# Edge pass by source: groups of 256 edges, two a step, with the one-hots on GpSimd and the directions in PSUM

## The chip, the cores and the metric

The kernel runs on one core of a Trainium2 chip. The metric is the device time of one execution in microseconds (us). Below, the engines are named as the profile names them: PE is TensorE, DVE is VectorE, ACT is ScalarE, POOL is GpSimd, SP is SyncE. All arithmetic of the part in question is float32.

## The reference, cut to what matters

The program computes two message-passing layers on a graph with 12500 nodes and 200000 edges. The change touches the second layer, and of that only the last pass over the edges:

```
xs, xv = s[dst], v[dst]                       # features of the other node: 64 scalars, 32 vectors
rhat = edge_attr / |edge_attr|; sh1 = sqrt(3) * rhat
w = relu(edge_feature @ W_fc1) @ W_fc2        # w0..w4
out0a = w0 * xs;   out0b = w3 * (xv . sh1)
out1a = (w1 * xs) x sh1;   out1b = w2 * xv;   out1c = w4 * cross(xv, sh1)
agg = segment_sum([out0a, out0b, out1a, out1b, out1c], src) / 32
```

An earlier stage has already worked out a row of 325 numbers for each edge (a product `y` of w1 * xs, w4 * xv, the source node, the direction, w2 * xv, w0 * xs and the dot product) and has scattered these rows in DRAM in the order of their source node. What is left for the pass in question: the outer product of `y` with the direction, the cross product with the direction, and the sum over all edges of a node.

## The kernel before, in words

The 98 blocks of 128 nodes are each summed by matmuls with one-hot matrices. The rows lie sorted by source. `group_table` (line 478) cuts them into groups of at most `size` rows, none of which spans two blocks, and writes a table of four entries per group: first row, first node, a flag that is 0 where a new block starts, and the block to store to (0 if the group isn't the last of its block). `groups_of` (line 51) gives the number of groups that the loops run over: 488 groups of 512 (`G1`) before. The earlier passes by destination use 880 groups of 256 (`G`), two of them in one step, so 440 steps.

The pass is `edges_gnn1` (line 1963). One step handles one group: 512 rows, laid out as 128 partitions times `TILES` = 4. The engines run loops of their own, unrolled by `UNROLL` = 4, and meet at semaphores:

- SP (line 1990) waits until the matmuls of the step four back are done (a row buffer is free), loads the four table entries of the group into registers (`load_ints`, line 56: one TENSOR_LOAD), issues one DMA of 512 rows (line 2004), waits until the sum of the step `LATE1` = 6 back is there, and issues the store of that sum (line 1996). The store has a condition: only the last group of a block is stored, the others issue and move nothing. `settle` (line 146) is a semaphore increment after a wait.
- ACT (line 2018) writes `y` times the direction into the row: 12 ACTIVATE instructions a step.
- DVE (line 2029) computes each row's node number in its block (`local`, line 2051), four products of w4 * xv with parts of the direction (`left` and `right`, lines 2053 to 2056), the one-hot matrix (`hot`, line 2062, 128x512), the cross product as their difference (line 2065), and adds the matmul result of two steps back to the running sum (`add_group`, line 2041).
- PE (line 2072) multiplies, for each of the 4 tiles, the one-hot matrix with the row of 384 columns (line 2083). A float32 matmul stands in the trace as two instructions.
- POOL does nothing in this pass (`idle`).

Four row buffers (`U`), two one-hot buffers and four PSUM banks for the sums decouple the engines. The pass begins and ends with a barrier of all engines. Its neighbours are `to_source_order` (which scatters the rows) and `after_gnn1`.

The same two-groups-a-step form of SP's loop is already used in the pass by destination (`edges_gnn0`, line 1367): there SP loads eight table entries at once, issues two loads for each half (lines 1424 and 1425) and two conditional stores (line 1410).

## Time and profile before

| | us |
|---|---|
| median of three runs | 7882.81 (7875.97 to 7886.57) |
| the profiled execution | 7880.1 |
| its span, first to last instruction | 7878.5 |
| the pass by destination in it | 1223 to 3530 |
| the pass by source in it (`edges_gnn1`) | 6290 to 7686 |
| the stage after it | 7686 to 7879 |

Over the whole span PE is busy for 7207.1 us (91%), DVE for 6373.6 us (81%), ACT for 4839.5 us (61%), POOL for 3682.5 us (47%). These shares mix stages with different limits. Barriers separate the stages, so the time of the program is the sum of the times of its stages, and the change has to be priced in the stage that it touches. SP does no arithmetic. In the views it appears as `SPq`: register loads, register arithmetic and DMA issues, none of which count as busy time of an engine.

### The profile page before, as it was taken

What the parts mean: (1) busy time and instruction counts of PE and PEld (TensorE: products, weight loads), DVE (VectorE), ACT (ScalarE), POOL (GpSimd) and SP (SyncE); (2) the same over time, 40 slices, a digit from 0 to 9 for tenths busy, and PEclk for the clock granted to TensorE, in tenths of its full rate; (3) what the DMA queues carried; (4) which work ended last, traced back from release to release, by engine and by line L of the source; (5) the groups of instructions that cost most, each with busy time, mean ns of one, the idle gap of its engine ahead of it and who ended that gap; (6) DMA issues with size and microseconds to landing.
All of it is one profiled execution on the core that took longest, in us unless ns stands there. A gap on an engine that the chain in (4) does not pass through costs nothing. (4 is left out here: it accounts for less than half of the span.)

```text
span 7878.5 us, 175527 instructions
## 1 busy us (share of the span) xinstructions
PE 7207.1 (91%) x30300; PEld 4702.9 (60%) x30300; DVE 6373.6 (81%) x17116; ACT 4839.5 (61%) x19030; POOL 3682.5 (47%) x4034
## 2 busy tenths in 40 slices
PE   5885598999999999989989999999999799999997
PEld 1110134555555555558878888888888655555556
DVE  6998587888888888864457777777777699999994
ACT  0496125777777777753335555555555499999993
POOL 0000136777777777742247777777777600000002
PEclk9999999999999999985579999999999899999999
DMA  0002222333333333383346666666665378888878
GB/s 16 4 0 94 55 75 64 75 77 79 80 82 83 86 86 88 89 62 118 117 138 191 190 188 188 184 184 185 179 183 175 91 243 250 248 252 250 252 239 269
DMA packets 1133117, 1085.58 MB, mean 138 GB/s; under 512 B 419394, under 2 KB 1040742, under 8 KB 1132350
## 3 DMA queue, kind: packets, MB, share of 16 engines
q1 hardware_dynamic: 938958, 630.55, 29.9%
q0 software_dynamic: 194096, 454.39, 19.6%
q14 instruction: 49, 0.40, 0.0%
q8 instruction: 14, 0.23, 0.0%
HBM read 724.70 MB, written 622.82 MB: 171 GB/s over the span
## 5 line engine op out<-in xcount | busy, mean ns | idle before, releaser
L1452 POOL DMA_INDIRECT edge_gath<-x,edge_src x1760 | 1700.9, 966 | 603.3 <-issue 542.8
L1955 POOL DMA_INDIRECT rows_by_source<-route_row,route_at x1760 | 1712.5, 973 | 574.1 <-issue 493.8
L2083 PE MATMUL edge_a<-edge_row,edge_hot 128*128 128x384 f32 x3904 | 1332.7, 494 | 93.2 <-ACT edge_row L2024 88.2
L2024 ACT ACTIVATE edge_row<-edge_row 128x32 f32<-128x32 f32 x5856 | 1272.8, 308 | 149.8 <-DMA edge_row<-rows_by_source 145.1
L1590 PE MATMUL edge_a<-edge_msg,edge_hot 128*128 128x384 f32 x3520 | 1265.4, 503 | 0.7 <-DVE edge_acc L1527 0.7
L2083 PEld LDWEIGHTS edge_a<-edge_row,edge_hot 128*128 128x128 f32 x3904 | 703.5, 189 | 721.9 <-issue 273.7
L1590 PEld LDWEIGHTS edge_a<-edge_msg,edge_hot 128*128 128x128 f32 x3520 | 637.9, 191 | 702.1 <-issue 349.8
L1483 ACT ACTIVATE edge_msg<-edge_ws,edge_ids 128x64 f32<-128x64 f32 x3520 | 882.5, 336 | 0.0
L1351 POOL DMA_DIRECT2D out<-node_out x98 | 52.9, 540 | 1533.4 <-DVE node_out L1289 1531.7
L1907 PE MATMUL route_w<-all_fc,route_hid 128*128 128x224 f32 x3520 | 744.2, 354 | 0.4
L1606 PEld LDWEIGHTS edge_w<-all_fc,edge_hid 100*128 100x128 f32 x3520 | 601.5, 191 | 149.4 <-ACT edge_hid L1491 35.4
L1606 PE MATMUL edge_w<-all_fc,edge_hid 100*128 100x192 f32 x3520 | 652.1, 328 | 25.0 <-ACT edge_hid L1491 24.9
L1907 PEld LDWEIGHTS route_w<-all_fc,route_hid 128*128 128x128 f32 x3520 | 632.2, 190 | 12.2 <-issue 12.2
L1472 ACT ACTIVATE edge_scaled<-edge_gath,edge_ids 128x160 f32<-128x160 f32 x1760 | 609.1, 418 | 2.1 <-DMA edge_gath<-x,edge_src 2.1
L1491 ACT ACTIVATE edge_hid<-edge_h 100x512 f32<-100x512 f32 x440 | 262.7, 597 | 528.8 <-PE edge_h L1600 528.7
L1884 PE MATMUL route_n<-route_node,route_hotT 128*128 128x160 f32 x3520 | 585.4, 309 | 0.0
L1527 DVE SCALAR_TENSOR_TENSOR edge_acc<-edge_acc,all_table,edge_a 128x384 f32<-128x384 f32 x880 | 536.4, 610 | 13.8 <-PE edge_a L1590 7.8
L1771 ACT ACTIVATE route_hid<-route_f 128x256 f32<-128x256 f32 x440 | 169.2, 384 | 578.0 <-PE route_f L1871 562.5
L1778 ACT COPY route_near<-route_n 128x640 f32<-128x640 f32 x440 | 304.9, 693 | 353.2 <-PE route_n L1884 341.3
L1600 PE MATMUL edge_h<-edge_eT,all_fc 10*100 10x512 f32 x880 | 488.8, 635 | 21.3 <-DMA edge_eT<-in_ea10T 21.3
L1742 DVE TENSOR_TENSOR route_w1x<-route_w,route_near 128x256 f32<-128x256 f32 x440 | 186.9, 425 | 397.2 <-PE route_w L1907 397.1
L1884 PEld LDWEIGHTS route_n<-route_node,route_hotT 128*128 128x128 f32 x3520 | 490.5, 190 | 28.8 <-issue 0.4
(283 smaller groups left out, 13496.0 us busy)
## 6 DMA issues: line engine op xcount, KB each, us to landing
edge_row<-rows_by_source SPq DMA_DIRECT2D x488, 650.0 KB
agg<-edge_acc SPq DMA_DIRECT2D x1368, 192.0 KB
route_node<-mixed SPq DMA_DIRECT2D x880, 80.0 KB
route_feat<-in_feat SPq DMA_DIRECT2D x880, 64.0 KB
node_agg<-agg SPq DMA_DIRECT2D x196, 192.0 KB
edge_gath<-x,edge_src POOLq DMA_INDIRECT x1760
rows_by_source<-route_row,route_at POOLq DMA_INDIRECT x1760
mixed<-node_mixed POOLq DMA_DIRECT2D x98, 176.0 KB
```

The lines of the kernel that those rows point to most:

```text
L1452: pool.indirect_dma_start(out=gath[u % SLOTS][:, j, :], out_offset=None, in_=x1, in_offset=bass.IndirectOffsetOnAxis(ap=src[u][:, j:j + 1] ...
L1472: last_ = nc.scalar.activation(gsc[u % 2][:, j, :], gath[u % SLOTS][:, j, :], ACT.Copy, scale=ids[u][:, j, R_EA:R_EA + 1])
L1483: last_ = nc.scalar.activation(msg[u % 2][:, j, 96 * (c + 1):96 * (c + 1) + MS], ws[u % 2][:, j, :], ACT.Copy, scale=ids[u][:, j, R_EA + 1 ...
L1527: nc.vector.scalar_tensor_tensor(acc[at][:, h, :], prev, table[:, 2, bass.ds(i * 2 + h, 1)], aps[h][:, 0:AGG0], ALU.mult, ALU.add).then_in ...
L1590: last_ = nc.tensor.matmul(aps[h][:, 0:AGG0], hot[v][:, 2 * h + j, :], msg[v][:, 2 * h + j, :], start=j == 0, stop=j == 1)
L1600: nc.tensor.matmul(hps[0:H0, :], Wn["fc1_0"][0:ATTR0, :], eT[u][:, :], start=True, stop=True).then_inc(fc1, 1)
L1606: last_ = nc.tensor.matmul(wps[v][:, j * W_STRIDE:j * W_STRIDE + WN0], hid[0:H0, j * P:(j + 1) * P], Wn["fc2_0"][0:H0, :], start=True, sto ...
L1884: last_ = nc.tensor.matmul(nps[:, j * W_STRIDE:j * W_STRIDE + D], hotT[v][:, j * P:(j + 1) * P], node[u][:, j // 2, :], start=True, stop=True)
L1907: last_ = nc.tensor.matmul(wps[:, j * W_STRIDE:j * W_STRIDE + WN1], hid[v][:, (j // 2) * P:(j // 2 + 1) * P], Wn["fc2_1"][:, (j % 2) * WN1 ...
L1955: pool.indirect_dma_start(out=rows_b, out_offset=bass.IndirectOffsetOnAxis(ap=at[u][:, j:j + 1], axis=0), in_=row[u][:, j, :], in_offset=N ...
L2024: last_ = nc.scalar.activation(triple(u, YSH)[:, j, c, :], row[u][:, j, B_Y:B_Y + MV], ACT.Copy, scale=direction(u, c, c + 1)[:, j, :])
L2083: last_ = nc.tensor.matmul(aps[u][:, 0:AGG1], hot[v][:, j, :], row[u][:, j, B_W2V:WIDE], start=j == 0, stop=j == TILES - 1)
```

## The change

- `G1` goes from 512 to 256 rows. The number of groups becomes 880, and `edges_gnn1` runs 440 steps with two groups each: the same 512 rows a step, as two halves.
- SP: one load of eight table entries a step, two row DMAs of 256 rows, two conditional stores; `LATE1` is 5 steps.
- POOL now makes the one-hots: four `tensor_scalar` (is_equal) instructions of 128x128 a step.
- PE gets a fifth matmul a step, `take_tail`: identity times the columns source and direction of all four tiles (20 columns) into the PSUM tile `tail`, one step ahead, before the four large ones. DVE reads node number and direction there, and writes `left` into PSUM too.
- DVE loses the one-hot and gets a second `add_group` a step, for PE now ends a sum after every two tiles.

The core of the diff:

```diff
-G, G1 = 2 * P, 4 * P
+G, G1 = 2 * P, 2 * P
-LATE0, LATE1 = 6, 6
+LATE0, LATE1 = 6, 5
...
-                found = load_ints(nc, mybir.EngineType.SP, ints[0:1, bass.ds(i, 1), :].rearrange("o g w -> o (g w)"), limits)
-                sp.dma_start(row[u][:, :, 0:ROW_B], group_rows(rows_b, found[0], G1)).then_inc(in_[u], 16)
+                found = load_ints(nc, mybir.EngineType.SP, ints[0:1, bass.ds(i * 2, 2), :].rearrange("o g w -> o (g w)"), limits * 2)
+                for h in range(2):
+                    sp.dma_start(row[u][:, 2 * h:2 * h + 2, 0:ROW_B], group_rows(rows_b, found[4 * h], G1)).then_inc(in_[u], 16)
                 if not before(i, LATE1):
-                    sp.wait_ge(acc_ready, i - LATE1 + 1)
+                    sp.wait_ge(acc_ready, (i - LATE1) * 2 + 2)
                     settle(sp, C)
-                    store((u - LATE1) % U, found[3])
+                    for h in range(2):
+                        store((u - LATE1) % U, h, found[4 * h + 3])
...
+        @block.gpsimd
+        def _(pool):
+            def step(i, u, k):
+                v = u % 2
+                pool.wait_ge(local_ready, i + 1)
+                if not before(i, 2):
+                    pool.wait_ge(summed, i * 2 - 2)
+                settle(pool, C)
+                for j in range(TILES):
+                    last_ = nc.gpsimd.tensor_scalar(hot[v][:, j, :], C["node_ramp"][:, :], local[v][:, j:j + 1], None, ALU.is_equal)
+                last_.then_inc(hot_ready, 1)
...
-                nc.vector.tensor_tensor(left[v][:, :, 0:2, :], wv[:, :, 1:3, :], bcast(direction(u, 2, 4), 3, MV), ALU.mult)
+                nc.vector.tensor_tensor(left[:, :, 0:2, :], wv[:, :, 1:3, :], bcast(direction(2, 4), 3, MV), ALU.mult)
...
-                nc.vector.tensor_tensor(hot[v][:, :, :], bcast(C["node_ramp"][:, :], 1, TILES), bcast(local[v][:, :], 2, P),
-                                        ALU.is_equal).then_inc(hot_ready, 1)
+                if not before(i, 2):
+                    add_group(*shifted(i, u, k, -2), 0)
                 dve.wait_ge(halves_ready, i + 1)
-                nc.vector.tensor_tensor(triple(u, CROSS), left[v][:, :, :, :], right[v][:, :, :, :], ALU.subtract).then_inc(crossed, 1)
-                if not before(i, 2):
-                    add_group(*shifted(i, u, k, -2))
+                nc.vector.tensor_tensor(triple(u, CROSS), left, right[v][:, :, :, :], ALU.subtract).then_inc(crossed, 1)
+                if not before(i, 2):
+                    add_group(*shifted(i, u, k, -2), 1)
...
+            def take_tail(i, u, k):
+                v = u % 2
+                pe.wait_ge(in_[u], k * 32 + 32)
+                if not before(i, 2):
+                    pe.wait_ge(crossed, i - 1)
+                settle(pe, C)
+                nc.tensor.matmul(tail_ps[v][:, 0:TILES * TAIL], C["ident"][:, :], row[u][:, :, B_SRC:B_SRC + TAIL],
+                                 start=True, stop=True).then_inc(tail_ready, 1)
+
             def step(i, u, k):
                 v = u % 2
+                if not (isinstance(i, int) and i >= n - 1):
+                    take_tail(*shifted(i, u, k, 1))
                 pe.wait_ge(hot_ready, i + 1)
                 pe.wait_ge(crossed, i + 1)
                 pe.wait_ge(spread_ready, i + 1)
-                for j in range(TILES):
-                    last_ = nc.tensor.matmul(aps[u][:, 0:AGG1], hot[v][:, j, :], row[u][:, j, B_W2V:WIDE],
-                                             start=j == 0, stop=j == TILES - 1)
-                last_.then_inc(summed, 1)
+                for h in range(2):
+                    if not before(i, 2):
+                        pe.wait_ge(acc_ready, (i - 2) * 2 + h + 1)
+                    for j in range(2):
+                        last_ = nc.tensor.matmul(aps[2 * v + h][:, 0:AGG1], hot[v][:, 2 * h + j, :], row[u][:, 2 * h + j, B_W2V:WIDE],
+                                                 start=j == 0, stop=j == 1)
+                    last_.then_inc(summed, 1)
...
-    ng1 = groups_of(n_edges, nb, G1, LONG_UNROLL)
+    ng1 = groups_of(n_edges, nb, G1, 2 * LONG_UNROLL)
```

## Rows read from the trace of the kernel before

**Rows 1.** Busy time by stretch: us, PE, PEld, DVE, ACT, POOL, granted clock, DMA share, GB/s
```profile
6290.00:7686.00 1396.00, 1332.72 (x3904) 703.48 (x3904) 1350.56 (x3905) 1272.75 (x5856) 0.00 (x0) 1.00 0.82 247
```

**Rows 2.** Groups by line in 6290:7690: busy us, mean ns, idle before and releasers
```profile
L2083 PE MATMUL edge_a<-edge_row,edge_hot 128*128 128x384 f32 x3904 | 1332.7, 494 | 93.2 <-ACT edge_row L2024 88.2 <-DVE edge_acc L2041 0.9 <-issue 0.8
L2024 ACT ACTIVATE edge_row<-edge_row 128x32 f32<-128x32 f32 x5856 | 1272.8, 308 | 149.8 <-DMA edge_row<-rows_by_source 145.1
L2062 DVE TENSOR_TENSOR edge_hot<-all_node_ramp,edge_local 128x512 f32<-128x512 f32 x488 | 337.8, 692 | 1.6 <-PE edge_a L2083 1.6
L2041 DVE SCALAR_TENSOR_TENSOR edge_acc<-edge_acc,all_table,edge_a 128x384 f32<-128x384 f32 x488 | 300.3, 615 | 1.9 <-PE edge_a L2083 1.8
...
L2053 DVE TENSOR_TENSOR edge_left<-edge_row 128x256 f32<-128x256 f32 x488 | 207.3, 425 | 0.0
```

**Rows 3.** Timeline of DVE over one step: start us, duration us, instruction
```profile
6899.48 0.61 DVE L2041 SCALAR_TENSOR_TENSOR edge_acc<-edge_acc,all_table,edge_a 128x384 f32<-128x384 f32 x1
6900.00 0.16 DVE L2051 TENSOR_TENSOR edge_local<-edge_row,all_table 128x4 f32<-128x4 f32 x1
...
6901.15 0.69 DVE L2062 TENSOR_TENSOR edge_hot<-all_node_ramp,edge_local 128x512 f32<-128x512 f32 x1
6901.75 0.56 DVE L2065 TENSOR_TENSOR edge_row<-edge_left,edge_right 128x384 f32<-128x384 f32 x1
6902.22 0.61 DVE L2041 SCALAR_TENSOR_TENSOR edge_acc<-edge_acc,all_table,edge_a 128x384 f32<-128x384 f32 x1
```

**Rows 4.** SP's waits, in 6300:7680 and in 1300:3500: total us, times, longest
```profile
SPq L149 <- PE edge_a L2083: 375.4, 457, 8.3
...
SPq L149 <- DVE edge_acc L1527: 369.8, 416, 4.7
```

**Rows 5.** SP's table loads in 6300:7680, 1300:3500, 4100:6200: ns min/median/max, starts
```profile
L58 SPq TENSOR_LOAD <-all_ints x487: 263/302/750, 6303.6 to 7678.3; - x163
...
L58 SPq TENSOR_LOAD <-all_ints x424: 683/693/975, 1300.2 to 3496.2; - x142
...
L58 SPq TENSOR_LOAD <-all_ints x411: 521/526/916, 4100.8 to 6195.9; - x137
```

**Rows 6.** SP's DMA issues by source line: ns min/median/max, first and last start
```profile
L2004 SPq DMA_DIRECT2D edge_row<-rows_by_source x488: 542/567/697, 6291.4 to 7673.1; - x163
...
L1424 SPq DMA_DIRECT2D edge_ids<-records x880: 342/354/1927, 1223.7 to 3498.2; - x176
...
L1425 SPq DMA_DIRECT2D edge_eT<-in_ea10T x880: 307/363/2468, 1224.3 to 3498.7; - x176
...
L1410 SPq DMA_DIRECT2D agg<-edge_acc x880: 73/96/367, 1252.7 to 3529.3; - x176
```

**Rows 7.** Timeline of SP in the pass by destination: start us, duration us
```profile
2404.01 0.37 SPq L1424 DMA_DIRECT2D edge_ids<-records  x1
2404.56 0.37 SPq L1425 DMA_DIRECT2D edge_eT<-in_ea10T  x1
...
2407.04 0.54 SPq L1410 DMA_DIRECT2D agg<-edge_acc  x2
```

**Rows 8.** Timeline of DVE over the two group tables, 880 then 488 groups
```profile
784.23 0.21 DVE L520 TENSOR_SCALAR groups_dst_up<-all_count 128x98 int32<-128x98 f32 x1 [7.68 <-PEq L90]
...
835.27 0.91 DVE L548 CAST all_ints<-groups_dst_wide 1x868 int32<-1x868 f32 x1
...
837.15 0.21 DVE L520 TENSOR_SCALAR groups_src_up<-all_count 128x98 int32<-128x98 f32 x1 [0.97 <-PEq L90]
...
876.66 0.57 DVE L548 CAST all_ints<-groups_src_wide 1x482 int32<-1x482 f32 x1
```

**Rows 9.** Groups by line elsewhere: the nearest to the operations that are added
```profile
L169 POOL TENSOR_SCALAR_AFFINE_SELECT all_ident<-all_ident 128x128 f32<-128x128 f32 x1 | 0.3, 283 | 0.1
...
L1916 PE MATMUL route_x<-all_outv,route_yT 128*128 128x64 f32 x1760 | 243.9, 261 | 0.6 <-ACT route_yT L1802 0.6
...
L1742 DVE TENSOR_TENSOR route_w1x<-route_w,route_near 128x256 f32<-128x256 f32 x440 | 186.9, 425 | 397.2 <-PE route_w L1907 397.1
```

More of the change, by code:

```diff
@@ L1972, in edges_gnn1 @@
         local = [a.sb(f"local{i}", [P, TILES]) for i in range(2)]
-        left = [a.sb(f"left{i}", [P, TILES, 3, MV]) for i in range(2)]
         right = [a.sb(f"right{i}", [P, TILES, 3, MV]) for i in range(2)]
-        acc = [a.sb(f"acc{i}", [P, AGG1]) for i in range(U)]
-        aps = [a.ps(f"a{i}") for i in range(U)]
+        acc = [a.sb(f"acc{i}", [P, 2, AGG1]) for i in range(U)]
+        aps = [a.ps(f"a{i}") for i in range(4)]
+        tail_ps, left_ps = [a.ps(f"tail{i}") for i in range(2)], [a.ps(f"left{i}") for i in range(2)]
         in_ = [a.sem(f"in{i}") for i in range(U)]
         acc_out = [a.sem(f"acc_out{i}") for i in range(U)]
-        local_ready, hot_ready, spread_ready, halves_ready, crossed, summed, acc_ready, zeroed = (
-            a.sem(s) for s in ("local_ready", "hot_ready", "spread_ready", "halves_ready", "crossed", "summed", "acc_ready", "zeroed"))
+        tail_ready, local_ready, hot_ready, spread_ready, halves_ready, crossed, summed, acc_ready, zeroed = (
+            a.sem(s) for s in ("tail_ready", "local_ready", "hot_ready", "spread_ready", "halves_ready", "crossed", "summed",
+                               "acc_ready", "zeroed"))
         block = ctx.enter_context(nc.Block())
-        idle(C, block.gpsimd)
-        def direction(u, lo, hi):
-            return row[u][:, :, B_SH + lo:B_SH + hi]
         def triple(u, lo):
@@ L2054, in step @@
-                nc.vector.tensor_tensor(right[v][:, :, 1:3, :], wv[:, :, 0:2, :], bcast(direction(u, 2, 4), 3, MV), ALU.mult)
-                nc.vector.tensor_tensor(left[v][:, :, 2, :], wv[:, :, 0, :], bcast(direction(u, 1, 2)[:, :, 0], 2, MV), ALU.mult)
-                nc.vector.tensor_tensor(right[v][:, :, 0, :], wv[:, :, 2, :], bcast(direction(u, 1, 2)[:, :, 0], 2, MV), ALU.mult)\
+                left = left_ps[v][:, 0:TILES * 96].rearrange("p (j c f) -> p j c f", j=TILES, c=3)
+                tail = tail_ps[v][:, 0:TILES * TAIL].rearrange("p (j w) -> p j w", j=TILES)
@@ new lines, in direction @@
+                def direction(lo, hi):
+                    return tail[:, :, 1 + lo:1 + hi]
+                dve.wait_ge(tail_ready, i + 1)
+                if not before(i, 2):
+                    dve.wait_ge(hot_ready, i - 1)
+                nc.vector.tensor_tensor(local[v][:, :].rearrange("p (h j) -> p h j", h=2),
+                                        tail[:, :, 0].rearrange("p (h j) -> p h j", h=2),
+                                        bcast(table[:, 1, bass.ds(i * 2, 2)], 2, 2), ALU.subtract).then_inc(local_ready, 1)
@@ L2078, in step @@
                 pe.wait_ge(spread_ready, i + 1)
-                if not before(i, U):
-                    pe.wait_ge(acc_ready, i - (U - 1))
-                for j in range(TILES):
-                    last_ = nc.tensor.matmul(aps[u][:, 0:AGG1], hot[v][:, j, :], row[u][:, j, B_W2V:WIDE],
-                                             start=j == 0, stop=j == TILES - 1)
-                last_.then_inc(summed, 1)
-            loop_pairs(pe, n, step, peel=1, step=U)
+                for h in range(2):
+                    if not before(i, 2):
[4 more added lines that the diff above has]
+                    last_.then_inc(summed, 1)
+            take_tail(0, 0, 0)
+            loop_pairs(pe, n - U, step, peel=1, step=U)
+            for i in range(n - U, n):
+                step(i, i % U, i // U)
 def program(nc, n_nodes, n_edges, A, Wd, out):
@@ L2134, in program @@
             turn_attributes(nc, C, attr0_a, turned_a, cols)
-        for i, name, size, m, behind in ((0, "dst", G, ng, 2 * LATE0), (1, "src", G1, ng1, LATE1)):
+        for i, name, size, m, behind in ((0, "dst", G, ng, 2 * LATE0), (1, "src", G1, ng1, 2 * LATE1)):
             group_table(nc, C, f"groups_{name}", counts[1 - i], nb, n_edges, size, m, behind, meta[i], tables[i], ints[i])
```

52 lines of the change are left out of this document (27 added, 25 removed).

## The prediction

> **What bounds the kernel now.** I read the busy time by stretch first. Barriers separate the stages, so only the pass by source and the table ahead of it can change. In this pass PE is busy for 1333 of 1396 us, DVE for 1351, ACT for 1273, the DMA engines for 0.82 of it [rows 1]: four resources within reach of each other. The groups by line then say which one is first. PE's idle time is mostly a wait for ACT and ACT's a wait for the rows from DRAM; DVE waits for next to nothing [rows 2]. The timeline gives the step of DVE: add to add 6902.22 - 6899.48 = 2.74 us without a gap [rows 3]. The mean step is (7673.1 - 6291.4)/487 = 2.837 us by the first and last start of its row DMA [rows 6]. So DVE's 2.74 us is the floor, and some 0.1 us a step is lost where rows land late.
>
> The view that decides is that of SP's waits, for SP shows no busy time. In 6300 to 7680 (1380/2.837 = 486 steps) it waits for 375.4 us [rows 4], with another 2.2 us behind it: 0.777 us a step. So SP works (1380 - 377.6)/486 = 2.06 us a step: a table load of 0.302 [rows 5], a row issue of 0.567 [rows 6], the store, and register work around them. It is serial, and its slack is 0.78 us.
>
> **The change part by part.**
>
> Number of steps: 98 + 200000/256 = 879, up to a multiple of 16: 880 groups, 440 steps instead of 488. At an unchanged step this would be worth 48 x 2.837 = 136 us. Each engine then does 512 rows a step as before.
>
> DVE: the one-hot goes, from start to start 6901.75 - 6901.15 = 0.60 us; one more add comes, 6900.00 - 6899.48 = 0.52 us [rows 3]. 2.74 - 0.60 + 0.52 = 2.66 us. No row shows DVE writing a large tile to PSUM or multiplying by a broadcast from there. Bounds for an instruction: +0 (a 128x256 product of which one input lies in PSUM takes 425 ns [rows 9], the same from SBUF 425 [rows 2]) and +0.06 (the add, with a PSUM input, takes 615 [rows 2], the cross product on the same 384 elements 0.56 [rows 3]). Below nothing I exclude: the element counts stay. Six instructions get a PSUM operand (node numbers, four products, the difference): 2.66 to 3.0 us; I take 2.7, by the row of the like shape.
>
> At this place the Trainium skill bears on the case: its page "Perfetto Trace Analysis", section "Optimizing Scalar/DVE Operations", puts DVE's access overhead at about 60 ns on SBUF and 125 ns on PSUM. By that DVE would come to an estimated 2.66 + 6 x 0.065 = 3.05 us a step, against 2.7 by the row. Either lies under the step of SP below, so the sum stays.
>
> PE: eight instructions of 1332.7/3904 = 0.341 us busy [rows 2] are 2.73 us with stretching; the fifth matmul (two instructions) costs between nothing, hidden, and 2 x 243.9/1760 = 0.28 us, by a 128x64 one [rows 9]. 2.7 to 3.0 us; I take 2.85. Its activity stays near the present one, so I price no change of clock (1.00 in the pass [rows 1]).
>
> ACT: 12 instructions, 1272.8/488 = 2.61 us a step [rows 2]. Unchanged.
>
> POOL: four one-hots of 128x128. The nearest row is a select of the same size, 283 ns [rows 9]: 1.13 us a step. The upper bound I set at four times that, 4.5 us, for it is another operation, with a pointer operand. I take 1.2 us. That is hidden: the one-hot is wanted when the cross product is ready, about 2.2 us after `local` in DVE's order; at 0.5 us an instruction it would begin to show, at 0.8 it would set the step.
>
> SP, the dear part. Terms of a step after:
> - table load of eight entries instead of four. The other two loops load eight: 0.693 and 0.526 us, against 0.302 [rows 5]. +0.22 to +0.39. I take +0.25, as the loop that also loads 0.302 here shows no sign of what slows the 0.693.
> - two row issues instead of one. An issue of 512 rows takes 0.567; issues of 128 pieces take 0.354 [rows 6]. For 256 rows the bounds are 0.342 (the least issue of 128 pieces) and 0.567; a straight line gives 0.43, I take 0.45, for here the pieces are long. Around each issue lie 2404.56 - 2404.01 - 0.37 = 0.18 us of register work [rows 7]. So +2 x 0.45 - 0.567 + 0.18 = +0.51 (bounds +0.30 and +0.75).
> - a second conditional store: two take 0.54 from the start of the first to the end of the second [rows 7], one alone 0.096 [rows 6]: +0.45 us, taken or not.
>
> Sum: 2.06 + 0.25 + 0.51 + 0.45 = 3.27 us, bounds 3.03 and 3.65. The pass by destination checks it, as its SP already runs this form: (2200 - 369.8)/424 = 4.32 us of work a step [rows 4, 5]. Without its two loads of attributes, 2 x (0.363 + 0.18), 3.23 are left; with two row issues of 0.45 in place of 0.354, +0.19; with the faster table load, -0.14: 3.28 us. I take 3.28.
>
> That is longer than every engine's step (2.7, 2.85, 2.61, 1.2), so what was hidden by 0.78 us of waiting decides: SP's slack is used up and its work sets the step. Behind its row issue wait ACT, PE's tail and DVE; behind its wait for the sum, only its own stores and the next load.
>
> The stage: 439 steps between first and last row load x 3.28 = 1440; the first five have no store, -5 (two stores of 0.45 each, and a wait); from the last row load to the end of the pass 14 us (before: 7673.1 to 7686 [rows 1, 6], now a second issue and store more). Together 1449, against 7686 - 6291.4 = 1394.6 before: +54 us.
>
> The table: it has 880 entries now, like the first. The first takes 835.27 + 0.91 - 784.23 = 51.9 us, the second 876.66 + 0.57 - 837.15 = 40.1 [rows 8]: +12 us, on the path.
>
> Sum: +54 + 12 = +66 on the profiled 7880.1 us (span 7878.5 plus 1.6) = 7946; the median of the runs lies 2.7 us above that, so 7949. Put as a formula, the change is 439 x step - 1374 us; it is nothing at a step of 3.13 us.
>
> The page "DMA: Bandwidth & Descriptors" of the Trainium skill, section "Latency and other measured facts", gives a floor of about 600 ns for a register load from memory. The trace goes below it (0.302 and 0.526 [rows 5]). By the page the load would be the estimated 0.60 instead of 0.55: 22 us more.
>
> **The rivals.**
>
> *Faster: SP is not the bound.* If the stores or issues overlap more than their rows elsewhere let one think, the step is that of PE, 2.85 us: 439 x 2.85 - 1374 = -123, so 7760. For it: today's step is set by the engines with SP at 73%. Against it: the lower bounds of all three SP terms together still make 3.03. At these lower bounds (3.03 to 3.16) SP sets the step and the result lies between 7839 and 7896: faster or the same.
>
> *Much slower: GpSimd sets the step.* It decides from 0.82 us an instruction. At 1.1 us (four times the select) a step takes 4.5 us: +600, so 8480. For it: no row shows a comparison on POOL. Against it: the select, same size and engine, took 283 ns.
>
> *Slower by coupling.* PE's tail matmul waits for the next step's rows in front of this step's matmuls, so that late rows now stop PE at once; before, only ACT and DVE met them. Rows already land late often (ACT waits 145 us for them [rows 2]). If that comes on top of SP's step, 3.5 us: +163, so 8045.
>
> *The change doesn't do what it says.* If DVE and POOL block each other, DVE's step grows by up to POOL's 1.13 to 3.83 us: 439 x 3.83 - 1374 = +307, 8190. Every DVE instruction has one input in PSUM, which speaks against it.
>
> **How the numbers follow.** SP sets the step and it comes out at 3.16 us or more (with the coupling): 0.72, likeliest at 3.28 = 7949. SP at its lower bounds: 0.10. Engines set the step: 0.12. GpSimd or blocking: 0.06. The likeliest case's own range is 3.16 to 3.6 us: 7896 to 8090. The whole range takes in the lower bounds of SP's terms and most of the coupling: 7800 to 8100. A measurement of this kernel can tell about 0.2% (16 us) from no change, that is a step of 3.09 to 3.17. Faster: 0.12 + 0.06 of the lower bounds = 0.18; same: their other 0.04 and 0.02 of the main case = 0.06; slower: 0.70 + 0.06 = 0.76.
>
> **What would show it.** If I am right: SP's waits fall from 0.78 us a step to under 0.2; the two issues and two stores lie in a chain without gaps; DVE, PE and ACT all wait, in the end for the row DMA, and their busy shares in the pass fall to 80 to 87%; the step is 3.2 to 3.4 us; eight-entry loads take 0.53 to 0.69 and row issues 0.40 to 0.50; the table for 880 groups takes 52 us. I am wrong if SP still waits for PE by 0.3 us or more a step (then its terms were oversized or overlap), if POOL's instructions take over 0.5 us and PE waits for them, or if the step is under 3.1 us.

## The result and the profile after

The changed kernel takes 8109.5 us (median; 8103.2 to 8111.9) against 7879.4 for the one before, run beside it: a ratio of 1.029, 95% interval 1.0272 to 1.0308. It is slower by 230 us where 70 were forecast, and 9 us outside the range.

The profiled execution has a span of 8110.3 us, 231.8 more than before. Its rows in the pass by source, first the busy time of 6300 to 7900 (columns as in [rows 1]), then SP's waits in 6400 to 7880 (as in [rows 4]), the groups by line of 6310 to 7900 (as in [rows 2]), and SP's table loads and DMA issues by line (as in [rows 5, 6]):

```profile
6300.00:7900.00 1600.00, 1382.52 (x4355) 755.36 (x4355) 1188.24 (x3485) 1156.73 (x5235) 1031.66 (x1759) 0.99 0.64 194
...
SPq L149 <- PE edge_a L2116: 1.5, 1, 1.5
...
L2116 PE MATMUL edge_a<-edge_row,edge_hot 128*128 128x384 f32 x3481 | 1241.2, 499 | 3.5 <-POOL edge_hot L2041 1.1
L2026 ACT ACTIVATE edge_row<-edge_row 128x32 f32<-128x32 f32 x5235 | 1156.9, 308 | 448.7 <-DMA edge_row<-rows_by_source 448.5
L2041 POOL TENSOR_SCALAR edge_hot<-all_node_ramp,edge_local 128x128 f32<-128x128 f32 x1744 | 1017.0, 601 | 563.0 <-DVE edge_local L2073 563.0
...
L2076 DVE TENSOR_TENSOR edge_left<-edge_row,edge_tail 128x256 f32<-128x256 f32 x436 | 182.8, 419 | 0.0
...
L2101 PE MATMUL edge_tail<-edge_row,all_ident 128*128 128x20 f32 x874 | 160.2, 260 | 219.7 <-DMA edge_row<-rows_by_source 214.6 <-issue 0.7
...
L2073 DVE TENSOR_TENSOR edge_local<-edge_tail,all_table 128x4 f32<-128x4 f32 x436 | 70.7, 162 | 381.9 <-PE edge_tail L2101 381.7
...
L58 SPq TENSOR_LOAD <-all_ints x412: 525/530/1151, 6400.7 to 7876.6; - x138
...
L2003 SPq DMA_DIRECT2D edge_row<-rows_by_source x824: 542/558/582, 6401.5 to 7878.0; - x165
...
L1994 SPq DMA_DIRECT2D agg<-edge_acc x824: 79/84/352, 6403.4 to 7879.5; - x165
```

The second row is the one to read first. SP waited 375.4 us in this pass before [rows 4]; it now waits once, for 1.5 us. So SP's own list is the step. From there the wait can be followed down: ACT's and TensorE's idle time ends with the row DMA, the DMA is late because SP issued it late, DVE waits for TensorE's copy and POOL for DVE. All are idle for a quarter or more of this stretch, but TensorE (busy for 1382.5 of 1600 us).

By the first and last start of the row DMAs the step is 3.589 us, times 439. The time splits up so: the pass from its first to its last row DMA, 1575.7 us instead of 1381.7: +194. The first of them, at 6329.2 instead of 6291.4: +38. What follows the last is unchanged to a microsecond. Of the 38, 12 are the second group table, whose last cast ends at 888.36 after a start at 836.13, 52.2 us instead of 40.1 [rows 8]; it is the last of these two rows of DVE's timeline:

```profile
836.13 0.21 DVE L520 TENSOR_SCALAR groups_src_up<-all_count 128x98 int32<-128x98 f32 x1 [0.98 <-PEq L90]
...
887.44 0.92 DVE L548 CAST all_ints<-groups_src_wide 1x870 int32<-1x870 f32 x1
```

Another 20 are in the scatter stage ahead of the pass, which the change doesn't touch (2267.5 us from its first to its last indirect DMA instead of 2248.0); e8 below is about them. The last 6 lie further ahead, 5 of them in the pass by destination (from its first to its last gather 2289.5 us instead of 2284.3), and are not explained.

SP's timeline shows the chain (start, us, issues merged where they follow each other), first in the kernel before, then in the changed one:

```profile
6900.54 0.57 SPq L2004 DMA_DIRECT2D edge_row<-rows_by_source  x1
6901.60 0.09 SPq L1996 DMA_DIRECT2D agg<-edge_acc  x1
```

```profile
7002.13 1.31 SPq L2003 DMA_DIRECT2D edge_row<-rows_by_source  x2
7003.95 0.52 SPq L1994 DMA_DIRECT2D agg<-edge_acc  x2
7005.91 1.40 SPq L2003 DMA_DIRECT2D edge_row<-rows_by_source  x2
7007.83 0.52 SPq L1994 DMA_DIRECT2D agg<-edge_acc  x2
7009.35 1.30 SPq L2003 DMA_DIRECT2D edge_row<-rows_by_source  x2
```

Two issues take 1.3 us with the register work between them; one took 0.567 [rows 6]. Over 6400 to 7600 the mean from a step's first row issue to its first store is 1.07 us before and 1.84 after, and from there to the second store 0.46. The distances of 3.78 and 3.44 us between the pairs are a step with and one without the end of the loop, which stands after every fourth step: by position in the loop the steps take 3.53, 3.44, 3.46 and 3.93 us in the mean.

### The profile page after: what moved, and what is told of

Same layout as the page of the kernel before. It is cut to its first block and busy times, and to the rows that moved or that the text cites. A ratio compares the mean times of both kernels' runs of the same rounds, so it can differ in the third digit from the quotient of the medians.

```text
span 8110.3 us, 183897 instructions
## 1 busy us (share of the span) xinstructions
PE 7278.0 (90%) x30796; PEld 4769.6 (59%) x30796; DVE 6233.5 (77%) x16756; ACT 4731.9 (58%) x18454; POOL 4728.4 (58%) x5794
## 5 line engine op out<-in xcount | busy, mean ns | idle before, releaser
L1955 POOL DMA_INDIRECT rows_by_source<-route_row,route_at x1760 | 1731.9, 984 | 571.8 <-issue 521.2
L2026 ACT ACTIVATE edge_row<-edge_row 128x32 f32<-128x32 f32 x5280 | 1166.8, 308 | 450.6 <-DMA edge_row<-rows_by_source 450.5
L2041 POOL TENSOR_SCALAR edge_hot<-all_node_ramp,edge_local 128x128 f32<-128x128 f32 x1760 | 1026.3, 601 | 567.6 <-DVE edge_local L2073 567.6
L2116 PE MATMUL edge_a<-edge_row,edge_hot 128*128 128x384 f32 x3520 | 1254.8, 499 | 3.8 <-POOL edge_hot L2041 1.4
L2116 PEld LDWEIGHTS edge_a<-edge_row,edge_hot 128*128 128x128 f32 x3520 | 631.1, 189 | 390.3 <-DVE edge_acc L2058 4.6
L1527 DVE SCALAR_TENSOR_TENSOR edge_acc<-edge_acc,all_table,edge_a 128x384 f32<-128x384 f32 x880 | 535.7, 609 | 18.5 <-PE edge_a L1590 11.8
L2058 DVE SCALAR_TENSOR_TENSOR edge_acc<-edge_acc,all_table,edge_a 128x384 f32<-128x384 f32 x880 | 530.8, 603 | 1.2 <-PE edge_a L2116 0.9
```

The costliest lines, as they stand in the source:

```text
L1527: nc.vector.scalar_tensor_tensor(acc[at][:, h, :], prev, table[:, 2, bass.ds(i * 2 + h, 1)], aps[h][:, 0:AGG0], ALU.mult, ALU.add).then_in ...
L1955: pool.indirect_dma_start(out=rows_b, out_offset=bass.IndirectOffsetOnAxis(ap=at[u][:, j:j + 1], axis=0), in_=row[u][:, j, :], in_offset=N ...
L2026: last_ = nc.scalar.activation(triple(u, YSH)[:, j, c, :], row[u][:, j, B_Y:B_Y + MV], ACT.Copy, scale=row[u][:, j, B_SH + c:B_SH + c + 1])
L2041: last_ = nc.gpsimd.tensor_scalar(hot[v][:, j, :], C["node_ramp"][:, :], local[v][:, j:j + 1], None, ALU.is_equal)
L2116: last_ = nc.tensor.matmul(aps[2 * v + h][:, 0:AGG1], hot[v][:, 2 * h + j, :], row[u][:, 2 * h + j, B_W2V:WIDE], start=j == 0, stop=j == 1)
```

## The experiments

"Step" is always the distance from first to last row DMA over the number of steps. Ratios are to the kernel before, run beside the experiment, with 95% intervals. Rows of experiments are of 6400 to 7600 unless said otherwise.

### SP's terms taken away one at a time: e1, e2, e5

e1, one row issue a step:

```diff
-for h in range(2):
-    sp.dma_start(row[u][:, 2*h:2*h+2, 0:ROW_B], group_rows(rows_b, found[4*h], G1)).then_inc(in_[u], 16)
+sp.dma_start(row[u][:, :, 0:ROW_B], group_rows(rows_b, found[0], 2 * G1)).then_inc(in_[u], 16)
```

> The changed kernel with one row DMA of 512 rows a step in place of two of 256. It leaves out that the second half starts at its own place: it simply follows the first. Everything else stays, GpSimd's one-hots and the tail matmul too. Theory: SP's serial issue work sets the step of 3.59 us. One issue (0.56 us) and its register work (0.19 us) go, so the step falls to what the engines allow, about 2.9 us (tail, local and four one-hots of 0.60 us in series are 2.9): 8109 - 439 x 0.7 = about 7800, between 7770 and 7850. Rival 1, GpSimd's 4 x 0.60 us and the waits around them set the step: unchanged within 20 us. Rival 2, the landing of the rows sets it (row buffers come back too late): the same bytes in one piece, unchanged within 40 us.

Measured: 7886.2 us, ratio 0.9999 (0.9989 to 1.0009), step 3.076. One issue less is worth at least 0.51 us a step, 223 us in all, nearly the whole loss. It is "at least" since SP waits again, 92.9 us of 1200 or 0.24 a step: something else now sets the step, at 3.08 and not at the 2.9 expected, so that the time missed its band. With these waits taken off, SP's work is 2.84 us, 0.75 less than in the changed kernel.

e2, a table of four words a step (two first rows, two targets) in place of eight:

```diff
-found = load_ints(..., ints[0:1, bass.ds(i * 2, 2), :]..., limits * 2)
+found = load_ints(..., pairs[0:1, bass.ds(i, 1), :]..., [limits[0], limits[0], limits[3], limits[3]])
```

> The changed kernel with a table of four words for each pair of groups (two first rows, two store targets) in place of eight, so that SP loads four words a step. The result is the same in content. Theory: SP's load falls from a mean of 0.596 to the 0.346 us of the kernel before, all of it on the path: 439 x 0.25 = 110 us, to about 8000 (7980 to 8020), with 2 us more for making the table. Either rival: unchanged within 15 us.

Measured: 8002.5 us, ratio 1.0146 (1.0129 to 1.0163), step 3.332: -0.257 us, the forecast's +0.25 for the longer load to the hundredth. The load itself:

```profile
L58 SPq TENSOR_LOAD <-all_pairs x360: 301/307/890, 6401.7 to 7599.9; - x180
```

530 ns for eight words, 307 for four, as before [rows 5]; with the rare long ones the means are 598 and 341, and that is the 0.257. The Trainium skill ("DMA: Bandwidth & Descriptors", section "Latency and other measured facts") has a floor of about 600 ns for such a load; the medians of 530 and 307 both lie below it.

e5 adds to e2 that only one conditional store is issued, of the half that a register names:

```diff
-for h in range(2):
-    store((u - LATE1) % U, h, found[4 * h + 3])
+store((u - LATE1) % U, found[3], found[2])
```

> The changed kernel with a leaner SP list: four words a step (two first rows, one store target, which half) and a single conditional store, the half chosen by a register. It presumes that no pair of groups closes two blocks, which holds for these inputs. SP's work should be 3.33 - 0.45 = 2.88 us a step. Theory: below SP lies a second floor at 3.08 us, PE with the tail matmul in it (8 x 0.322 = 2.58 and 0.5 us for the tail, its two weight loads and the gap around them), which the run with one row issue already showed. So 7886 and some 3 us for making the table: 7875 to 7905. Rival: the 3.08 us of that run was SP's or the rows' own, and this one follows SP: 439 x 0.2 less, about 7800.

Measured: 7887.9 us, ratio 1.0007 (0.9998 to 1.0017), step 3.074, the same floor as e1's by another way. Rows of SP's waits and of TensorE's groups in e1, then in e5:

```profile
SPq L149 <- PE edge_a L2115: 92.9, 257, 1.4
...
L2115 PE MATMUL edge_a<-edge_row,edge_hot 128*128 128x384 f32 x3126 | 1110.3, 497 | 37.9 <-POOL edge_hot L2040 27.7
...
L2100 PE MATMUL edge_tail<-edge_row,all_ident 128*128 128x20 f32 x782 | 120.0, 231 | 2.9 <-DMA edge_row<-rows_by_source 2.2
```

```profile
SPq L149 <- PE edge_a L2125: 54.0, 191, 0.8
...
L2125 PE MATMUL edge_a<-edge_row,edge_hot 128*128 128x384 f32 x3129 | 1110.4, 497 | 37.3 <-POOL edge_hot L2050 26.8
...
L2110 PE MATMUL edge_tail<-edge_row,all_ident 128*128 128x20 f32 x782 | 119.7, 230 | 4.0 <-DMA edge_row<-rows_by_source 3.3 <-issue 0.2
```

TensorE is idle for 41 us of 1200 in both, and of that 27 us are waits for GpSimd's one-hots: the second floor is TensorE with its extra product, or the chain from this product over the local sources to the one-hots. h1 comes back to it.

### The two halves of the change apart: e3, e4

e3 keeps groups of 256 and gives VectorE its one-hots and SBUF directions back (no work for GpSimd, no extra product):

```diff
-nc.gpsimd.tensor_scalar(hot[v][:, j, :], C["node_ramp"][:, :], local[v][:, j:j + 1], None, ALU.is_equal)
+nc.vector.tensor_tensor(hot[v][:, :, :], bcast(C["node_ramp"][:, :], 1, TILES), bcast(local[v][:, :], 2, P), ALU.is_equal)
```

> Only the first part of the change: groups of 256, two a step, with the one-hots and directions on VectorE from SBUF as before (no work for GpSimd, no tail matmul). Theory: SP's list is that of the changed kernel, so the step stays at 3.59 us, although VectorE now has 2.74 + 0.52 = 3.26 us: about 8109, between 8080 and 8130. Rival 1 (GpSimd sets the step of the changed kernel): VectorE's 3.26 us would set it here, 8109 - 439 x 0.33 = 7965.

Measured: 8088.7 us, ratio 1.0256 (1.0239 to 1.0273), step 3.579. Groups of 256 by themselves make the step; the other edits hide behind SP to 0.01 us. Of the 21 us to the changed kernel, 20 are the scatter stage, which takes 2247.8 us here.

e4 is the reverse: groups of 512, with GpSimd's one-hots, TensorE's copy and directions in PSUM.

> Only the second part of the change: groups of 512, one a step, 488 steps as before, but with GpSimd's one-hots, the tail matmul and the directions in PSUM. SP's list is that of the kernel before (2.06 us a step), so it does not bind. Theory: VectorE drops to about 2.15 us, and the step is then that of PE (8 x 0.322 = 2.58 and the tail's 0.37 = 2.95 us) and of the chain tail, local, one-hots (2.9 us): 2.8 to 3.0 us, so 7879 - 18 to + 80, about 7910. Rival (GpSimd is the cause of the slowdown of the changed kernel): the step is 3.4 us or more, 8150 or above.

Measured: 8001.2 us, ratio 1.0148 (1.0131 to 1.0165), step 3.038 instead of 2.837, scatter stage 2267.6. Some 7910 was expected. So the second half of the change, which was to save time, costs 0.20 us a step by itself: it takes the one-hot's 0.60 us [rows 3] off VectorE and puts the extra product on TensorE.

### Who else pays for GpSimd's comparisons: e6, e7, h3, e8

e6 and e7 are e4 and e5 without the product; VectorE reads node numbers and directions from SBUF and keeps its halves there:

```diff
-nc.tensor.matmul(tail_ps[v][:, 0:TILES * TAIL], C["ident"][:, :], row[u][:, :, B_SRC:B_SRC + TAIL], ...)
-nc.vector.tensor_tensor(left_ps..., wv[:, :, 1:3, :], bcast(tail[:, :, 3:5], 3, MV), ALU.mult)
+nc.vector.tensor_tensor(left_sb..., wv[:, :, 1:3, :], bcast(row[u][:, :, B_SH + 2:B_SH + 4], 3, MV), ALU.mult)
```

> As the run with GpSimd's one-hots on groups of 512, but without the tail matmul: VectorE takes node numbers and directions from SBUF, and both its halves lie in SBUF. Theory that the tail on PE costs the 3.04 us: PE is back at 2.6 to 2.7, GpSimd at 2.4, VectorE at 2.15: step 2.75 to 2.85 and 20 us in the scatter stage, 7860 to 7910. Rival: VectorE's instructions with two SBUF inputs and GpSimd's, which read SBUF, shut each other out; then VectorE's 1.9 us and GpSimd's 2.34 us add up to 4.2 us or more a step: 7887 + 488 x 1.4 = 8570 or above. (The Trainium skill states this exclusion, in the page SBUF - State Buffer, section Who interferes with whom.)

> The lean SP list, groups of 256 two a step, and no tail matmul: VectorE reads from SBUF. If VectorE and GpSimd run side by side: SP's 2.88 us sets the step, 439 x (3.08 - 2.9) less than the lean run with tail, about 7810. If they shut each other out: 2.66 + 2.34 = 5.0 us a step, about 8700.

Measured: e6 8061.9 us, ratio 1.0226 (1.0209 to 1.0243), step 3.153; e7 7951.4 us, 1.0082 (1.0063 to 1.0101), step 3.218. Between the two theories, and the row says why; e4 first, then e6:

```profile
L2039 POOL TENSOR_SCALAR edge_hot<-all_node_ramp,edge_local 128x128 f32<-128x128 f32 x1583 | 923.2, 601 | 277.3 <-DVE edge_local L2067 277.3
...
L2069 DVE TENSOR_TENSOR edge_left<-edge_row,edge_tail 128x256 f32<-128x256 f32 x396 | 166.0, 419 | 0.0
```

```profile
L2038 POOL TENSOR_SCALAR edge_hot<-all_node_ramp,edge_local 128x128 f32<-128x128 f32 x1521 | 1146.5, 770 | 53.9 <-PE edge_a L2092 35.3 <-issue 7.4 <-DVE edge_local L2066 5.0
...
L2068 DVE TENSOR_TENSOR edge_left<-edge_row 128x256 f32<-128x256 f32 x380 | 164.9, 434 | 0.0
```

With VectorE's operands partly in PSUM a comparison takes 601 ns, with both in SBUF 770, while VectorE's own product goes from 419 to 434. The Trainium skill ("SBUF — State Buffer", section "Who interferes with whom") says that a VectorE instruction with two SBUF inputs contends with a GpSimd instruction that reads SBUF. These rows agree: 770 ns against 601. By the section "SBUF: two separate sides" of the same page of the Trainium skill, the one that comes second is blocked for the whole of the other. Full blocking these rows don't show: one at a time, four comparisons of 0.60 us and VectorE's five large instructions (means 434, 426, 337, 298 and 549 ns in e6) would come to 4.4 us a step, and the step has 3.15. The change's use of PSUM had its reason, then: four comparisons of 0.77 would be 3.08 us a step. e6 alone changes two things against e4, the place of the operands and TensorE's product; g4 and h3 below differ in the place and in VectorE's copy, and have 601 against 747 ns.

h3 is e7 with eight row buffers (see below), to have no other floor there.

> e7 (lean SyncE, GpSimd's one-hots, VectorE reading its directions from SBUF and writing its halves there, no copy) with eight buffers; it differs from g4 in the place of directions and halves alone. Theory: GpSimd's comparisons stay at 770 ns beside VectorE's instructions with two SBUF operands, 4 x 0.77 = 3.08 us a step and 0.05 between: 7890 to 7910, so some 100 above g4. Rival, the round held e7 and not the comparisons: 7790 to 7815.

Measured: 7956.8 us, ratio 1.0093 (1.0076 to 1.0109), step 3.209, as e7. The comparisons stay slow (747 ns). They fill 2.91 us of the step, and for the other 0.30 GpSimd waits for TensorE to free a one-hot buffer, which the theory had put at 0.05; the time is some 50 us above its band:

```profile
L2050 POOL TENSOR_SCALAR edge_hot<-all_node_ramp,edge_local 128x128 f32<-128x128 f32 x1491 | 1088.5, 747 | 111.7 <-PE edge_a L2113 111.7
```

e8 is the kernel before with one such comparison of 128x128 at its start, whose result nobody reads:

```diff
+nc.gpsimd.tensor_scalar(C["spare"][:, :], C["node_ramp"][:, :], C["ones_f32"][:, 0:1], None, ALU.is_equal).then_inc(done, 1)
```

> The kernel before with a single GpSimd comparison of 128x128 at the very start and nothing else. All runs with GpSimd's comparisons in the last pass have a scatter stage of 2267 us against 2248 us without them, although that stage comes first and is the same code. Theory: that such an instruction is in the program, wherever, makes GpSimd's indirect DMAs slower (984 ns against 973): +20 us, 7907. Rival: it depends on the loop in the last pass (where its code lies, what the pass before left): unchanged, 7887 within 8 us.

Measured: 7903.9 us, ratio 1.0026 (1.0016 to 1.0036), step 2.842. POOL's groups in 3500 to 6400 of e3 (no comparison in the program), e8 (one, 4 ms earlier) and the changed kernel (1760, all later):

```profile
L1955 POOL DMA_INDIRECT rows_by_source<-route_row,route_at x1760 | 1712.3, 973 | 570.9 <-issue 490.1 <-ACT route_row L1809 60.3 <-ACT route_row L1816 11.9
```

```profile
L1957 POOL DMA_INDIRECT rows_by_source<-route_row,route_at x1760 | 1732.1, 984 | 573.7 <-issue 487.4 <-ACT route_row L1811 74.8 <-DVE route_at L1712 6.7
```

```profile
L1955 POOL DMA_INDIRECT rows_by_source<-route_row,route_at x1760 | 1731.9, 984 | 571.8 <-issue 521.2 <-ACT route_row L1809 38.7 <-ACT route_row L1816 6.4
```

Each of 1760 indirect DMAs takes some 11 ns longer, 20 us in all, in every kernel of this study whose program holds the comparison, and in none without (before, e3, g3). That the comparison brings it is shown; by what way is not known, nor whether another instruction in its place would do the same. The gathers of the pass by destination don't follow it: they take 966 or 973 ns, with the comparison and without.

### The round of a row buffer: e9 to e11, g1 to g4, h1, h2

The next three take TensorE's product away and let VectorE copy the 20 columns to PSUM one step ahead, in e5 (e9), e4 (e10) and the changed kernel (e11):

```diff
-nc.tensor.matmul(tail_ps[v][:, 0:TILES * TAIL], C["ident"][:, :], row[u][:, :, B_SRC:B_SRC + TAIL], ...)
+nc.vector.tensor_copy(tail_ps[u % 2]..., row[u][:, :, B_SRC:B_SRC + TAIL])   # for i + 1, in step i
```

> The lean SyncE of e5 (four table words, one conditional store a step), with TensorE's 20-column product taken out and the same 20 columns copied to PSUM by VectorE itself, one step ahead. Directions and halves stay in PSUM, so no VectorE instruction reads two SBUF operands beside GpSimd's comparisons except the last subtraction's one. Theory: e5's step of 3.07 us was TensorE with its extra product (some 0.5 us of it); without it TensorE has some 2.6, VectorE about 2.8 (0.09 more than with TensorE's copy), GpSimd 2.4, and SyncE's lean work, about 2.9, sets the step: 7888 - 439 x 0.17 = 7810, range 7800 to 7835. Rival: e5's step was not TensorE's but the chain copy, local source, comparison, product, which stays: 7880 to 7900. Second rival: the comparisons slow down to 770 ns as in e7 because VectorE reads SBUF in the copy too: 4 x 0.77 = 3.1 us a step, 7890 to 7950.

> e4 (groups of 512 edges, GpSimd's one-hots, directions in PSUM) with the same exchange: VectorE's copy of 20 columns one step ahead for TensorE's product. Theory: e4's step of 3.04 us falls to VectorE's or ScalarE's 2.75 to 2.8: 8001 - 486 x 0.26 = 7875, range 7860 to 7895, near the kernel before only because the scatter stage pays some 20 us for the comparisons. Rival, the chain or GpSimd sets the step: 7950 to 8010.

> The changed kernel with that exchange alone; SyncE's list is untouched. Theory: SyncE sets 3.59 us a step whatever TensorE does, so the time stays at 8109, within 8095 to 8120. Rival: TensorE's extra product has a part of the step there too (TensorE was 86% busy): 8109 - 439 x 0.2 = 8020 or less.

Measured: e11 8111.5 us, ratio 1.0292 (1.0277 to 1.0308), step 3.586, as expected: SP sets it whatever TensorE does. e9 and e10 missed, and with the wrong sign: e9 8003.6 us, 1.0153 (1.0139 to 1.0167), step 3.313; e10 8086.9 us, 1.0259 (1.0243 to 1.0275), step 3.202. TensorE has less work than in e5 and e4, VectorE 0.18 us more (the copy), and neither is full at the longer step. e10's SP waits, the groups of its copy and of TensorE, and a timeline (of DVE, with one row each of POOL and PE) show where:

```profile
SPq L149 <- PE edge_a L2103: 431.0, 373, 2.5
...
L2050 DVE COPY edge_tail<-edge_row 128x20 f32<-128x20 f32 x374 | 68.0, 182 | 280.4 <-DMA edge_row<-rows_by_source 278.5
...
L2103 PE MATMUL edge_a<-edge_row,edge_hot 128*128 128x384 f32 x2994 | 1046.8, 495 | 154.8 <-issue 74.3 <-DVE edge_acc L2060 68.8 <-POOL edge_hot L2039 8.3
...
7003.37 2.33 POOL L2039 TENSOR_SCALAR edge_hot<-all_node_ramp,edge_local 128x128 f32<-128x128 f32 x4 [0.44 <-PE edge_a L2103]
7003.43 0.28 DVE L2077 TENSOR_TENSOR edge_right<-edge_row,edge_tail 128x128 f32<-128x128 f32 x1
...
7005.11 0.18 DVE L2050 COPY edge_tail<-edge_row 128x20 f32<-128x20 f32 x1 [1.39 <-DMA edge_row<-rows_by_source]
...
7005.32 0.61 DVE L2060 SCALAR_TENSOR_TENSOR edge_acc<-edge_acc,all_table,edge_a 128x384 f32<-128x384 f32 x1
7005.86 0.55 DVE L2084 TENSOR_TENSOR edge_row<-edge_left,edge_right 128x384 f32<-128x384 f32 x1
7006.32 0.15 DVE L2072 TENSOR_TENSOR edge_local<-edge_tail,all_table 128x4 f32<-128x4 f32 x1
...
7006.64 2.85 PE L2103 MATMUL edge_a<-edge_row,edge_hot 128*128 128x384 f32 x8 [0.73 <-DVE edge_acc L2060]
```

SP waits for TensorE to free a row buffer, and VectorE for the row that SP then fetches: a ring. The DMA behind it is not the DMA engines' rate but the one row tile that may be refilled only when its product is done. In e10 the ring closes through VectorE's list. The copy for step i + 1 stands there ahead of the add and the subtraction of step i, so the subtraction waits for the next row. TensorE's product starts right behind the subtraction (at 7006.64, after 7005.86 + 0.55 = 7006.41), when the one-hots have been ready since 7003.37 + 2.33 = 7005.70. Over the pass the product starts 0.21 us after the subtraction and 0.69 after the last one-hot, in the mean. The product of step i thus hangs on a row that SP can ask for only when the product of step i - 3 is done: of four buffers, three steps, 3 x 3.20 = 9.6 us. The starts and ends in the trace fill it: product 2.83, to the issue 0.69, from there to the row's first use 4.55, from the next row's first use to the product 1.55.

The copy ahead also puts 7006.32 - 7005.11 = 1.21 us between a row's arrival and its local sources, and so GpSimd's start; g1's expectation goes by this delay. g1 takes back both (the copy in the step that uses it, the local sources from the row), g2 doubles the buffers on top, g3 doubles those of the kernel before, g4 those of e9 with g1's order:

```diff
-    U = UNROLL
+    U = 2 * UNROLL
```

> e10 (groups of 512, GpSimd's one-hots, directions in PSUM by VectorE's copy), with the copy made in the step that uses it and the local sources computed from the row itself, so that GpSimd starts right behind. Theory of the round: four row buffers give four steps for a round of refill, directions, one-hots and product; e10's round was 4 x 3.20 = 12.8 us, and 1.0 to 1.2 us of it lay between the copy and the local sources. Without that, 11.7 us or 2.92 a step: 8087 - 488 x 0.28 = 7950, range 7930 to 7975. Rival, an engine's own work sets the step (ScalarE 2.64, VectorE 2.3, TensorE 2.6): 2.7 to 2.75, or 7850 to 7875. Second rival, what slowed e10 is VectorE's copy disturbing GpSimd or TensorE: no gain, 8060 to 8090.

> g1 with eight row and sum buffers in place of four, and nothing else. Theory of the round: with eight buffers the round no longer binds, and the step is that of the engine with the most work, ScalarE at 2.64 to 2.70: 7884 + 20 (the scatter stage) - 488 x 0.15 = 7830, range 7810 to 7850, which beats the kernel before. Rival, the floor is not the round: the time stays at g1's.

> The kernel before with eight row and sum buffers in place of four (its eight sums share four PSUM banks as before). Its step is 2.837, of which VectorE has 2.66 and TensorE 2.65 of work. Theory of the round: its round is shorter by GpSimd's part, 4 x 2.84 = 11.3 us, and binds only now and then; eight buffers give 0.05 to 0.12 a step, 7884 - 487 x 0.08 = 7845, range 7825 to 7865. Rival, VectorE sets every step: 7875 to 7887.

> Groups of 256 edges with e5's lean SyncE (four words, one conditional store), VectorE's copy in its own step, eight buffers. Theory of the round: SyncE's 2.9 us or VectorE's 2.85 sets the step: 7888 - 439 x 0.17 = 7812, range 7800 to 7840. Rival, the floor of 3.07 in e5 was neither TensorE's product nor the round: 7880 or more.

| kernel | us | ratio (95%) | step |
|---|---|---|---|
| g1 | 7921.9 | 1.0039 (1.0024 to 1.0055) | 2.852 |
| g2 | 7862.8 | 0.9961 (0.9947 to 0.9975) | 2.724 |
| g3 | 7847.1 | 0.9945 (0.9931 to 0.9959) | 2.735 |
| g4 | 7792.5 | 0.9873 (0.9858 to 0.9888) | 2.830 |

Busy time, in this order (columns as in [rows 1]), each kernel's own:

```profile
6400.00:7600.00 1200.00, 1153.15 (x3362) 608.70 (x3363) 1000.09 (x3363) 1099.74 (x5046) 980.23 (x1682) 1.00 0.84 248
```

```profile
6400.00:7600.00 1200.00, 1190.85 (x3511) 632.07 (x3510) 1031.28 (x3513) 1134.36 (x5270) 1024.23 (x1757) 1.00 0.85 259
```

```profile
6400.00:7600.00 1200.00, 1198.50 (x3501) 626.86 (x3500) 1200.00 (x3500) 1133.50 (x5255) 0.00 (x0) 1.00 0.85 258
```

```profile
6400.00:7600.00 1200.00, 1174.22 (x3370) 601.97 (x3368) 1177.35 (x3769) 1091.96 (x5017) 977.38 (x1676) 1.00 0.83 248
...
SPq L149 <- DVE edge_acc L2067: 7.5, 5, 2.0
```

The ring is shown. g1's change of order gave 0.35 us a step, and its time came out 8 us below its band. That a delay of 1.21 us over four steps would give a like number, 0.30, is luck: by the rows above it was the subtraction that ended last in e10. In g1 it is the one-hots, which take GpSimd 2.4 us and took VectorE 0.6 in the kernel before; they end 0.18 us ahead of the product, and the ring has its four steps, 11.4 us. Eight buffers gave another 0.13. In g2 TensorE is then busy for 1191 of 1200 us at 2.72 us a step, in g3 TensorE and VectorE are both full at 2.735. So g2 missed its band (7810 to 7850) by 13 us, for TensorE set its step and not ScalarE at 2.64 to 2.70. The kernel before lost 0.10 us a step to its four buffers, the "some 0.1 us" that the prediction saw from [rows 3, 6]; and a one-hot moved to GpSimd could bring next to nothing even there, since TensorE's own 2.72 stands right behind VectorE's 2.74. The edit doubles the sum buffers and the length of the loop's body along with the row buffers, and no run takes these apart; that SP waits for TensorE's products and VectorE for rows in the kernel before, and neither does in g3, speaks for the row buffers.

g4 is the fastest kernel of the study, 100 us below the one before and 8 below its band: fewer steps (440), a lean SP list that takes all of its 2.83 us (7.5 us of waits), and everything else just under it. Like e5 it presumes that no pair of groups closes two blocks.

h1 and h2 are e5 and the changed kernel with eight buffers:

> e5 (groups of 256, lean SyncE, TensorE's 20-column product kept) with eight row and sum buffers; it differs from g4 in who copies the directions. If TensorE's product is a floor of its own (its main products 2.6, 0.47 more for the product), the step stays at 3.05 to 3.08 and the time at 7880 to 7895. Rival, e5's floor was the round of four buffers: the step falls to g4's 2.83, 7790 to 7815.

> The changed kernel with eight row and sum buffers and nothing else. If SyncE's own list sets its step, eight buffers bring nothing: 8100 to 8118. Rival, the round shares in it: 8000 to 8080.

Measured: h1 7870.4 us, ratio 0.9986 (0.9977 to 0.9996), step 3.033, 10 us below its band; h2 8077.9 us, 1.0243 (1.0226 to 1.0260), step 3.515. h1's busy time and its wait of TensorE:

```profile
6400.00:7600.00 1200.00, 1155.56 (x3951) 710.86 (x3950) 1078.71 (x3161) 1042.02 (x4738) 921.24 (x1581) 1.00 0.78 234
...
PE edge_a L2125 <- POOL edge_hot L2050: 43.6, 192, 0.3
```

h1's floor hardly moves, so e5's 3.07 had at most 0.04 from its buffers, and the rest goes with TensorE's product: g4, without it, is at 2.830. Against g2's bare 2.72 the 20-column product costs 0.31 us, 0.22 as busy time of TensorE (2.92 us a step instead of 2.70) and 0.09 as waits. For the product also stands at the head of a chain: local sources, one-hots, main products. All over h1's pass the main products start 0.13 to 0.17 us after the last one-hot. Whether TensorE's load or this chain is the floor no run tells; they lie within 0.11 us. h2 lies 22 us below its band and so in the rival's (8000 to 8080), by which the round of the buffers has a part in the step. But SP doesn't wait there at all, as little as in the changed kernel; of the 0.074 us a step 0.05 are the loop's end, taken half as often (the steps by position are 3.41 to 3.59 and 3.82 once in eight), and the rest I can't place.

## Why the prediction was right or wrong

*What bounds the kernel now.* Right, as far as it went: SP's slack was the number that decided. The 0.1 us a step "where rows land late" was the ring of four buffers, which g3 removed.

*The mechanism.* Right. SP's waits fell from 0.78 us a step to nothing, the other engines wait for its row DMAs, and the half of the change that touches SP's list makes the step (e3: 3.579).

*The step that failed: the term "two row issues instead of one"*, +0.51 us, with 0.45 for an issue of 256 rows, near the straight line in the number of pieces from 0.354 to 0.567. 256 rows take 0.558, as much as 512 [rows 6]. From a step's first row issue to its first store the changed kernel takes 1.84 us, against 1.07 in the kernel before and 1.13 in e1 (means of the traces). So the second issue with all register work around it costs 0.71 to 0.77 us, about the upper bound of 0.75, and e1 without its waits gives 0.75 too. The term was undersized by 0.20 to 0.26 us a step, some 90 to 115 of the 160 us that were missing.

*The other terms of SP.* The load: +0.25 taken, 0.257 by e2. The second store: +0.45 taken, and 0.46 from the first store's start to the second's: right. g4 agrees, as it lies 3.332 - 2.830 = 0.50 below e2, 0.05 of it by the loop's end. Of 3.59 - 2.06 = 1.53 us some 0.05 are left that nobody priced, or 20 us. The step of 3.59 lies inside the bounds of 3.03 to 3.65 and in the likeliest case's own 3.16 to 3.6, and the prediction's formula makes 8084 of it; the time left its range by what came on top outside the pass.

*Outside the pass.* The table, +12, came out to the microsecond. The scatter stage's 20 us were in no sum: "Barriers separate the stages, so only the pass by source and the table ahead of it can change" is the sentence that e8 refutes. That was a term at nothing, and it is what carried the time over 8100.

*The engines.* DVE 2.7 us and no surcharge for PSUM: right, it is busy for 2.72 us a step, and a 128x256 product with an operand and a result there takes 419 ns against 425 [rows 2]. The dearer PSUM access of the Trainium skill ("Perfetto Trace Analysis", section "Optimizing Scalar/DVE Operations"), which would have made an estimated 3.05, does not show in these rows. PE 2.85: undersized. The product costs 0.31 us, just over its bound of 0.28, on top of 2.72: 3.03 in h1. Hidden in the changed kernel, it is what kept e1 and e5 from gaining. The busy shares of DVE and ACT fell to 74 and 72%, further than the 80 to 87% named as a sign, since the step is longer than 3.28. POOL 1.2: half of the true 2.4, for a comparison takes 601 ns and not the select's 283. The prediction had said that it begins to show at 0.5; on the sum it had no effect here, behind SP, but in g1 it did, as a link of the ring, and in h1.

*The rivals.* "SP is not the bound", "GpSimd sets the step" and "DVE and POOL block each other" are out by 1.5 us of waits, 563 us of POOL's idle time and the 419 ns of VectorE's product beside the comparisons, no more than before. The coupling by the product's wait came nearest with its 8045, but it is not the cause: e11 and e3, without that product, have steps of 3.586 and 3.579.

## What to carry to other kernels

A queue's list of issues is an engine: count its time per step, and when its slack is spent, price each further DMA at a full issue and its register work, since half the rows took as long to issue. When work moves to an idle engine, ask not only whether it fits in the step, but by how much it lengthens the way from a buffer's refill to its release; buffers times the step must cover that way, and doubling the buffers is the cheap test. An instruction for the next step, put into an engine's list ahead of this step's last one, hands its wait on to this step and takes a buffer off the ring. A stage behind a barrier can still change when an instruction is added elsewhere in the program, so compare the stages' lengths first.

## What the hardware did that was not expected

- A row DMA's issue on SP takes 0.558 us for 256 rows and 0.567 for 512. A conditional store that moves nothing takes 0.08 as an issue and 0.46 with its register work.
- One 128x128 comparison in GpSimd's program, at its start or in its last pass, makes its 1760 scatter DMAs 984 ns instead of 973.
- A comparison takes 601 ns beside VectorE products of which one operand lies in PSUM, 747 to 770 beside those with two in SBUF, while these grow by 12 to 47 ns in e6: the two share, at a price mostly to GpSimd.
- A 20-column product, two instructions with a mean of 224 to 231 ns, takes 0.31 us of the step when TensorE and what hangs on it are the bound.
